# Cross attentions with the keys projected ahead of the values, and rows of maxima written by ScalarE instead of a DMA

### What is the reference?

```python
# layer 0; layer 1 is the same without the mask and with an output projection Wo, bo
q = split_heads(x @ Wq.T + bq)            # 8 x 16 x 100 x 16
k = split_heads(ctx_1024 @ Wk.T + bk)     # 8 x 16 x 361 x 16
v = split_heads(ctx_1024 @ Wv.T + bv)
scores = einsum('bhqd,bhkd->bhqk', q, k) / sqrt(16)
scores = where(mask[:, None] == 0, -1e9, scores)
out = einsum('bhqk,bhkd->bhqd', softmax(scores, -1), v)
x = layernorm(x + out)
```

### Which lines change?

Three things are altered in both cross attentions. The keys of element s+2 are projected in units 1 and 2 of element s and its values in units 4 and 5, where it was the other way about; for the first two elements this is done ahead of the loop. `max_rows` turns four heads at a time, one matmul per head onto partition 0, instead of eight heads on four partitions. ScalarE writes the negated rows straight into partition 0 of `q2b`; the buffer `xmr` and the DMAs from it are gone, and `k3` and `q2` swap their even and odd partitions so that partition 0 is free for the rows. In the start of the first layer's and the second's cross attention some steps are reordered (context load ahead of the query transfers, first block of lower queries after the third context's split, the output bias product ahead of the values).

```diff
@@ -266,16 +266,16 @@
                             sp.wait_ge(sem("x_k3set"), 3 * int(x[1]) + s - s0 + 1)
                         else:
                             sp.wait_ge(sem("x_sp"), 6 * (s - 2))
-                        for to, i, n in (("k2", 0, 0), ("k2", 1, 1), ("k3", 0, 0)):
+                        for to, i, n in (("k2", 0, 0), ("k2", 1, 1), ("k3", 1, 0)):
                             for e in range(2):
                                 sp.dma_start(xa[to][s % 3][i::2, e::2].bitcast(F32), xa["ks"][n][64 * e:64 * e + 64].bitcast(F32)).then_inc(sem("x_" + to), 16)
 
                     def queries(j, *which):
                         n = PAIRS * int(x[1]) + j
-                        sp.wait_ge(sem("x_qL"), n + 1)
-                        for to, i, half in (("q1", 0, 0), ("q1", 1, 0), ("q2", 0, 1)):
+                        for to, i, half in (("q1", 0, 0), ("q1", 1, 0), ("q2", 1, 1)):
                             if to not in which:
...
@@ -283,12 +283,6 @@
                             for e in range(2):
                                 sp.dma_start(xa[to][i::2, e::2].rearrange("p m b q -> p m (b q)").bitcast(F32),
                                              xa["qst"][half][64 * e:64 * e + 64].bitcast(F32)).then_inc(sem("x_" + to), 16)
-
-                    def max_rows(s, gp):
-                        sp.wait_ge(sem("x_mr"), 2 * s + gp + 1)
-                        sp.wait_ge(sem("x_q2b"), s + 1)
-                        for j in range(4):
-                            sp.dma_start(xa["q2b"][s % 2][1:2, j, 2 * gp:2 * gp + 2].bitcast(F32), xa["mr"][j:j + 1].bitcast(F32)).then_inc(sem(f"x_m{gp}"), 16)
 
                     contexts(s0)
                     if l == "a1":
@@ -302,28 +296,25 @@
                 if l in ("x0", "x1"):
                     if l == "x1":
                         keys(s0)
+                    contexts(s0 + 2)
                     queries(0, "q1", "q2")
-                    contexts(s0 + 2)
                     keys(s0 + 1)
                     if l == "x0":
                         masks(2)
-                    max_rows(s0, 0)
                     if l == "x0" and LAYERS > 3:
                         load_weights("a1", [0])
                     queries(1, "q1")
+                    keys(s0 + 2)
                     for s in range(s0, s0 + B):
                         t = s - s0
                         if t in (2, 4):
                             queries(t // 2 + 1, "q1")
                         if t in (0, 2, 4):
                             queries(t // 2 + 1, "q2")
-                        max_rows(s, 1)
+                        if t and t + 2 < B:
+                            keys(s + 2)
                         if t + 3 < B:
                             contexts(s + 3)
-                        if t + 1 < B:
-                            max_rows(s + 1, 0)
-                        if t + 2 < B:
-                            keys(s + 2)
                         if l == "x0" and t + 3 < B:
                             masks(s + 3)
                         if l == "x0" and LAYERS > 3 and t in (3, 5):
...
@@ -480,11 +471,11 @@
 
                     nc.gpsimd.memset(xa["q2"][:].bitcast(F32), 0.0).then_inc(sem("x_q2set"), 1)
                     lower_queries(0)
-                    g.wait_ge(sem("quarter"), 1)
-                    block_queries(s0)
                     if l == "x0":
                         penalty(1)
                     split_context(s0 + 2)
+                    g.wait_ge(sem("quarter"), 1)
+                    block_queries(s0)
                     lower_queries(1)
                     if l == "x0":
                         penalty(2)
...
@@ -748,11 +739,11 @@
                             rr = slice(32 * j, 32 * j + 32)
                             nc.scalar.activation(xa["q1b"][s % 3][rr, j], xa["q1"][rr, :, s % 2].bitcast(F32), ACT.Copy).then_inc(sem("x_q1b"), 1)
 
-                    def max_rows(s, gp):
-                        act.wait_ge(sem("x_msp"), 2 * s + gp + 1)
-                        if s or gp:
-                            act.wait_ge(sem("x_m0" if gp else "x_m1"), 64 * (s + gp))
-                        nc.scalar.activation(xa["mr"][:].rearrange("p g q -> p (g q)"), PB[0:4, 7, 0:ST], ACT.Copy, scale=-1.0).then_inc(sem("x_mr"), 1)
+                    def max_rows(s, gr):
+                        act.wait_ge(sem("x_msp"), 4 * s + gr + 1)
+                        act.wait_ge(sem("x_q2b"), s + 1)
+                        nc.scalar.activation(xa["q2b"][s % 2][0:1, :, gr], PB[0:1, 7, 0:2 * ST].rearrange("p (j q) -> p j q", j=4), ACT.Copy,
+                                             scale=-1.0).then_inc(sem("x_mr"), 1)
 
                     def exponentials(s, n):
...
                     queries(0, 7)
                     for m in range(KH):
                         upper_keys(s0 + 1, m, 6 - m)
-                    block_queries(s0)
                     context_values(s0 + 1, 0, 4)
                     context_values(s0 + 1, 2, 3)
                     split_context(s0 + 2)
-                    if l == "x1":
-                        act.wait_ge(sem("x1_oTp"), 1)
-                        nc.scalar.activation(xa["oH"][:, 0], PB[:, 5, 0:ST].rearrange("p (t q) -> p t q", t=KH), ACT.Copy).then_inc(sem("x1_oH"), 1)
+                    block_queries(s0)
                     queries(1, 7)
+                    for m in range(KH):
+                        upper_keys(s0 + 2, m, 6 - m)
+                    context_values(s0 + 2, 0, 4)
+                    max_rows(s0, 0)
+                    context_values(s0 + 2, 2, 3)
+                    max_rows(s0, 1)
                     block_queries(s0 + 1)
-                    context_values(s0 + 2, 0, 6)
-                    max_rows(s0, 0)
-                    context_values(s0 + 2, 2, 5)
                     for s in range(s0, s0 + B):
                         t = s - s0
                         even = (t - 2) // 2 if t >= 2 and t % 2 == 0 else None
                         exponentials(s, 0)
                         if t:
                             keep_outputs(s - 1)
-                        max_rows(s, 1)
+                        max_rows(s, 2)
                         exponentials(s, 1)
+                        max_rows(s, 3)
                         if t and t + 2 < B:
-                            context_values(s + 2, 0, 7)
+                            upper_keys(s + 2, 0, 7)
                         exponentials(s, 2)
                         if t and t + 2 < B:
-                            context_values(s + 2, 2, 7)
+                            upper_keys(s + 2, 1, 7)
                         exponentials(s, 3)
                         if t + 1 < B:
                             max_rows(s + 1, 0)
                         exponentials(s, 4)
-                        if t + 2 < B:
-                            upper_keys(s + 2, 0, 7)
+                        if t + 1 < B:
+                            max_rows(s + 1, 1)
+                        if t and t + 2 < B:
+                            context_values(s + 2, 0, 7)
                         exponentials(s, 5)
-                        if t + 2 < B:
-                            upper_keys(s + 2, 1, 7)
+                        if t and t + 2 < B:
+                            context_values(s + 2, 2, 7)
                         if l == "x0" and even is not None:
                             keep_x(l, even, 3)
                         if l == "x1" and even is not None:
...
+                    lower_keys(s0 + 2, 0, 6)
+                    maxima(s0, range(4, 6))
+                    lower_keys(s0 + 2, 1, 5)
+                    maxima(s0, range(6, XH))
                     for s in range(s0, s0 + B):
                         t = s - s0
                         even = (t - 2) // 2 if t >= 2 and t % 2 == 0 else None
-                        maxima(s + 1, range(0, 5))
+                        maxima(s + 1, range(0, 4))
                         if l == "x1" and even is not None and even:
...
@@ -1605,13 +1608,13 @@
                             nc.tensor.matmul(PB[0:S, h % 2, 0:NK], xa["q1b"][s % 3][:, h % 4, h // 4], xa["k2"][s % 3][:, h // 4],
                                              start=True, stop=True).then_inc(sem("x_mp"), 1)
 
-                    def max_rows(s, gp):
-
-                        pe.wait_ge(sem("x_mx"), 16 * s + 8 * gp + 8)
-                        free(7, "x_mr", 2 * s + gp + 1)
-                        for g in range(2):
-                            h = 8 * gp + 4 * g
-                            ins = nc.tensor.matmul(PB[0:4, 7, S * g:S * g + S], xa["mx"][:, s % 2, h:h + 4], identR[0:S, 0:S], start=True, stop=True)
+                    def max_rows(s, gr):
+
+                        pe.wait_ge(sem("x_mx"), 16 * s + 4 * gr + 4)
+                        free(7, "x_mr", 4 * s + gr + 1)
+                        for j in range(4):
+                            h = 4 * gr + j
```

(104 more changed lines are left out.)

### What does the profiler show before the change?

One profiled execution on the slowest core, in us unless ns is written; L12 is line 12 of the kernel. 1 busy time (PEld: TensorE's weight loads), 2 busy tenths in 40 slices (PEclk: granted clock), 3 DMA queues, 4 the chain that ended last, 5 costly groups with the idle time before them and its releaser, 6 DMA issues.

```text
span 1081.1 us, 16712 instructions
## 1 busy us (share of the span) xinstructions
PE 852.9 (79%) x6304; PEld 763.6 (71%) x6304; DVE 590.0 (55%) x1134; ACT 377.8 (35%) x669; POOL 378.3 (35%) x229
## 2 busy tenths in 40 slices
PE   4997667877775959999776989885876877768994
PEld 3887556766664959999665768675665756658994
DVE  3766443434342362787676766655533444327786
ACT  3433434344423441355011131224344444413331
POOL 2522502343520422252045496954023231033441
PEclk9978688888877879999888999998888888859998
DMA  6101332223212210110010000014124221011110
GB/s 198 46 0 48 84 79 63 65 69 99 54 56 73 80 39 6 73 52 27 1 35 1 1 1 0 20 35 120 39 71 106 72 66 43 2 44 45 44 44 31
DMA packets 33398, 54.89 MB, mean 51 GB/s; under 512 B 6972, under 2 KB 26204, under 8 KB 32208
## 3 DMA queue, kind: packets, MB, share of 16 engines
q1 hardware_dynamic: 32790, 51.31, 16.6%
q10 hardware_dynamic: 542, 2.68, 0.8%
HBM read 30.34 MB, written 0.82 MB: 29 GB/s over the span
## 4 chain that ended last, share of the span: by engine, by line
PE 58%; DVE 15%; issue 6%; DMA 6%; SPq 6%; POOL 4%; ACT 4%; DVEq 0%; POOLq 0%; ACTq 0%
PE PB L1439 32%; PE PB L1605 5%; PE PB L1648 4%; DMA k<-ksL 3%; PE PB L1880 3%; PE PB L1632 3%; PE PB L1633 3%; SPq L271 2%; PE PB L1861 2%; SPq L291 2%; PE PB L1630 2%; SPq L284 1%; DVE xn L964 1%; DVE kg L1319 1%; DMA q2b<-xmr 1%
## 5 line engine op out<-in xcount | busy, mean ns | idle before, releaser
L1605 PE MATMUL PB<-k,q1b 128*100 128x362 f32 x256 | 101.1, 406 | 85.6 <-DMA k<-ksL 70.4
L762 ACT ACTIVATE xp<-PB 128x800 f32<-128x800 f32 (+1 forms) x96 | 80.5, 839 | 171.7 <-PE PB L1633 171.5
L1605 PEld LDWEIGHTS PB<-k,q1b 128*100 128x100 f32 x256 | 48.2, 190 | 106.5 <-DMA k<-ksL 73.1
L1149 DVE TENSOR_REDUCE xmx<-PB 100x1 fp32r<-100x361 f32 x128 | 66.3, 531 | 69.6 <-PE PB L1605 67.7
L1632 PE MATMUL PB<-q1b,k 128*128 128x400 f32 (+1 forms) x192 | 76.2, 397 | 6.9 <-DMA q2b<-xmr 5.2
L1146 DVE CUSTOM_DVE_ANT_0 slotH<-PB,pen 100x361 fp32r<-100x361 f32 x64 | 34.2, 534 | 83.2 <-PE PB L1605 82.7
L1251 DVE TENSOR_TENSOR hL<-h,hH 128x400 fp32r<-128x400 f32 x64 | 62.9, 995 | 22.2 <-ACT hH L850 22.2
L1633 PE MATMUL PB<-q2b,k 128*128 128x400 f32 (+1 forms) x192 | 74.7, 389 | 0.0
L549 POOL TENSOR_TENSOR vp<-a1v,rows 100x4096 f32<-100x4096 f32 x8 | 68.5, 8561 | 1.9 <-ACT a1v L879 1.9
L423 POOL TENSOR_TENSOR cL<-craw,cH 128x768 fp32r<-128x768 f32 x16 | 29.0, 1810 | 110.7 <-ACT cH L644 110.6
L1439 PE MATMUL PB<-xH,slotH 128*128 128x256 f32 (+3 forms) x136 | 43.2, 318 | 26.3 <-DVE xL L1040 13.8
(11 more groups left out here) (290 smaller groups left out, 2549.9 us busy)
## 6 DMA issues: line engine op xcount, KB each, us to landing
k<-ksH SPq DMA_DIRECT2D x64, 181.0 KB, 3.1
f0raw<-we_dram SPq DMA_DIRECT2D x8, 1024.0 KB, 4.8
craw<-ctxT_dram SPq DMA_DIRECT2D x16, 384.0 KB, 3.4
k<-ksL SPq DMA_DIRECT2D x32, 181.0 KB, 3.2
f1raw<-wf_dram SPq DMA_DIRECT2D x12, 384.0 KB, 3.2
q<-qstH SPq DMA_DIRECT2D x32, 100.0 KB, 2.4
wraw<-wx_dram SPq DMA_DIRECT2D x5, 512.0 KB, 3.6
q2b<-xmr SPq DMA_DIRECT2D x128, 0.8 KB
```

Of the source, the lines that this page charges most:

```text
L762: nc.scalar.activation(xa["p"][0:CHUNK[c], c, 2 * gp:2 * gp + 2].rearrange("p g j q -> p g (j q)"), PB[0:CHUNK[c], bank:bank + 2, 0:2 * ST ...
L1149: ins = nc.vector.tensor_reduce(at, sc, AX.X, ALU.max)
L1605: nc.tensor.matmul(PB[0:S, h % 2, 0:NK], xa["q1b"][s % 3][:, h % 4, h // 4], xa["k2"][s % 3][:, h // 4], start=True, stop=True).then_inc(s ...
```

### How fast was the old version?

| | |
|---|---|
| time, median of 3 (lowest to highest) | 1077.62 us (1077.19 to 1079.46) |
| profiled execution: time, span of its trace | 1082.95 us, 1081.1 us |
| TensorE matmuls busy | 852.9 us, 79% of the span |
| TensorE weight loads busy | 763.6 us, 71% |
| VectorE busy | 590.0 us, 55% |
| ScalarE busy | 377.8 us, 35% |
| GpSimd busy | 378.3 us, 35% |
| mean granted clock of TensorE | 0.872 |
| chain that ended last: TensorE, VectorE, DMA, SyncE's queue, issue | 58%, 15%, 6%, 6%, 6% |

### What was predicted before the run?

TensorE was taken to pace the steady cross attentions, stopping once per element. 1077.6 us less 94 gained, plus 10 for one-row turns and 35 for bank 7, gave 1028.6; some 5 us more back gave 1024 us, range 990 to 1052.

### Faster or slower?

New time over old: 0.9931, so faster.

The changed kernel takes 1071.07 us (median of 20 runs, 1063.14 to 1078.89) against 1077.41 us of the kernel before (20 runs, 1073.71 to 1082.72). The ratio is 0.9931, with a 95% interval from 0.9911 to 0.9952. Faster, but by some 6 us and not by 53.

The account below looks back on a forecast made before the run.

Parts of the forecast that it names:

- the keys' transfers held up the next element: Cross attentions: TensorE stops once per element until six key transfers land for the first maximum, 70.4 us in twelve stops.
- all of the wait, 70 us and 14 us for the slow clock behind it: At the twelve stops: keys projected about 8 us earlier land in time, so the 70 and the 14 us should go.
- The forecast's way to a slower kernel: Element's end: ScalarE, late with block copies, holds bank 7 about 3.5 us twice in sixteen elements, 112 us; 1106 us, chance 0.04.
- The new wait at bank 7: Before first keys and first values: a second row of maxima holds bank 7, some 1.3 us twice per element, 35 us.
- The transfers of the maxima's rows: Rows of maxima no longer pass through a DMA: 5.2 us before the L1632 matmuls and 5 us elsewhere go, 10 in all.
- The one-row turns: On TensorE, sixteen one-row turns replace four per element: an estimated 0.6 us more per element, 10 us in all.
- The reserve of 5 us for the starts: A higher clock and a shorter start of each attention may together give back some 5 us more.
- The clock's return: After the stops: TensorE's slow clock, 0.62 against 0.33 us for the maximum's matmul, should go, gaining 14 us.
- a stop costs 1.2 us by the clock: After each stop in the cross attentions: an estimated 1.2 us lost to TensorE's lower clock level, 14 us in all.

### Why the prediction had the direction right and the size wrong

The main cause of the small gain: 70.4 us of waits for the keys' transfers went, but 35.5 us of them came back at the same places as waits for four copies on ScalarE that had been hidden underneath. The rows of maxima and the keys in mid-element then made two waits of their own, 20.8 us at bank 7 and 18.1 us more behind VectorE's maxima. The kernel went from 1077.41 to 1071.07 us (ratio 0.9931) where 1024 us was forecast, with 990 as the lower and 1052 as the upper end.

- **That the keys' transfers held up the next element was right.** This wait was 70.4 us in twelve stops before. In the changed kernel none is left in the loops; 10.1 us for such transfers stand in the starts of the two attentions. With the loop's order of values before keys put back, it was 55.4 us in ten stops again and the kernel took 1081.08 us instead of 1071.07.
- **That all of the wait, 70 us and 14 us for the slow clock behind it, would be gained was wrong, and this is the step that failed.** It took the last thing waited for as the only one. The same matmul also reads `q1b`, four copies that ScalarE makes at the end of the element. In the kernel before they ended 0.4 to 4.6 us ahead of it, 36.1 us over the twelve stops, so of the wait itself no more than that could be gained; with the keys early, the matmul waited for the copies, 35.5 us in twelve stops. With the four copies moved to the middle of the element and nothing else, the changed kernel took 1031.57 us, 39.5 us less. The same move in the kernel before was worth 1.3 us (ratio 0.9979, 0.996 to 0.9999), since there the transfers ended later still. The Trainium skill says, in "PSUM — Partial Sum Buffer", section "Engine vs sequencer instructions", that the queues of ScalarE, VectorE and GpSimd are strictly first in, first out. The trace agrees: the copies ran at 233.76 us, right behind the 0.75 and 0.54 us of the queries' projection that stands ahead of them in ScalarE's program, and TensorE stood still for 3.55 us.
- **The copies were named, but for another harm.** The forecast's way to a slower kernel had them hold bank 7 for 3.5 us twice per element, 112 us in all. In the changed kernel no wait for them at bank 7 shows, and none for the rows there is over 1.1 us.
- **The new wait at bank 7 was foreseen in kind; its number was too high.** 35 us were put down for it: some 1.25 us twice in each of fourteen elements. In the loop keys and values follow the rows in five elements of each attention only, so TensorE waited in twenty places, 20.8 us in all and 1.1 us at the most. With the keys and values put ahead of the second row of maxima in the bank, on TensorE and ScalarE alone, the changed kernel took 1044.48 us: 26.6 us less, of which 5.1 us are shorter waits for the maxima.
- **VectorE's part was missing.** TensorE's wait for the maxima grew from 12.0 to 30.1 us; with the loop's order put back it was 11.3 us. VectorE does its maxima and its half of the keys in one order, and now stood between maxima 3 and 4 until the keys had been projected and copied by ScalarE, idle for 3.50 us in one element. The next maxima on TensorE waited until VectorE had read an earlier one out of one of their two banks. With VectorE taking the lower keys one and two maxima later, on top of the bank's order, the time fell by another 14.4 us, to 1030.04 us.
- **The transfers of the maxima's rows: right in the wait, but the part did not pay.** The 10 us of waits for them are gone. The one-row turns were put at 10 us; they keep TensorE busy for 23.9 us where the old turns took 9.3 us, 14.6 us more, counted with overlap. With the loop's order put back and the rows still written by ScalarE the kernel was at 1.0029 (0.9999 to 1.0058) of the kernel before, with 20.9 us of waits at bank 7 and 325.3 us in the middle six elements of both attentions against 295.0 us. What the edges of the loops gained, 19.3 us in the first elements alone, hid this loss.
- **The reserve of 5 us for the starts was too small.** The first element of the two attentions took 32.5 us after against 51.6 us before, 7.6 us of it by shorter stops and the rest, as far as the program tells, because the third element's keys are projected ahead of the loop; no run alters the starts alone. The middle six elements of both took 312.2 us against 295.0 us. Against the kernel before the whole gain lies at the edges of the loops; the middle, for which a gain was forecast, lost 17.2 us. That the direction came out right rests on a term that was reserve only, and is luck in part.
- **The clock's return was counted in full and came in part.** The mean granted clock rose from 0.872 to 0.909, but stops of 1.3 to 3.6 us remained at the start of each element. In the middles of the two attentions 0.85 and 0.87 was granted before and 0.92 and 0.95 after. With only the order around bank 7 and on VectorE altered it was 0.91 and 0.91, with only the copies moved 0.95 and 0.99, and with both 0.99 and 0.97: the stops for the copies held it down. That a stop costs 1.2 us by the clock was an estimate, and no run measures it alone. The Trainium skill says in "TensorE: Matmul & The Clock Gate", section "HAM oscillation — how this bites in real kernels", that a kernel whose TensorE waits for DMA in every step of its loop falls back to 1.2 GHz again and again. The traces agree: 0.85 was granted in the middle of the first attention with stops of 5 to 7 us for transfers, and the first maximum behind eleven of the twelve stops took 0.62 us against 0.33 us ahead of one.

The two sets of moves were worth 39.5 and 41.0 us alone and 79.2 us together, so they are separate losses and neither hid the other. With both the kernel took 991.83 us; the forecast of 1024 us without its 35 us for bank 7 is 989 us. That the two lie so near is luck in part, as the first elements gave more than the forecast had for the starts.

### What carries over to other kernels?

Before a wait is counted as gain, list everything else that the waiting instruction needs, and read from the trace when each of these was ready: the gain is the distance to the second-last, here 3 us of each 6 us stop on average (36.1 of 70.4 us). When work is moved on one engine, move its partners on the others as well: a step that goes TensorE, ScalarE, VectorE in the middle of a stream of another such chain stops both, unless each engine has a piece of the other stream to do meanwhile. And a bank shared by two such steps wants the quick one and the slow one spaced apart, not back to back.

### What was not expected of the hardware?

Not every wait costs just what it shows. The twelve stops for the block copies were 35.5 us, and taking them away brought 39.5 us: in the profiled executions TensorE was idle for 32.2 us less and busy for 11.5 us less, at a higher granted clock. The twenty waits at bank 7, 1.1 us at the most, were different. With the bank's order altered, they and the shorter waits for maxima came to 24.7 us less and the time to 26.6 us less, while TensorE was busy for as long as before (849.1 against 848.4 us). An "issue" wait in the profile can be a semaphore: ten stops put down to it, 29.4 us in all, vanished when ScalarE's copies, which ended 0.1 us ahead of TensorE's next start, were made earlier. And a row of 400 numbers on one partition takes ScalarE 0.48 us, against 0.32 us for the 4 x 200 copy that it replaces, with two such copies where there was one:

```profile
L745 ACT ACTIVATE q2b<-PB x64: 474/477/497, 126.6 to 924.8; 1x400 fp32r<-1x400 f32 x64
```
